# Group norm with linear attention: all loads in SyncE's queue, all stores in ScalarE's, and VectorE's results ahead of its transposes

## The edit

SyncE's queue now issues every load of images 2 to 15, in the order of the parts, each quarter behind the wait for its own store. ScalarE's queue issues every store except half of the last image's. Some of ScalarE's stores stand at other places between its copies, and its copy of q comes behind the second variance copy. The biases, gamma and bv are loaded once six of the first image's parts are in, and GpSimd's product of bv and ScalarE's wait for the small inputs come later. On TensorE the next image's first mean and variance products come earlier among the last sums. On VectorE the last two rounds of transposes come later, behind results, and the next image's statistics come in another order.

```diff
--- before.py
+++ after.py
@@ -251,16 +251,14 @@
             for c in range(PARTS):
                 for r in (0, 1):
                     load_part(sp, 0, c, r)
-                if c == 1:
-                    with nc.allow_non_contiguous_dma(reason="one bias per partition"):
-                        sp.dma_start(b_raw[0:D, :], bq.rearrange("(p a) -> p a", a=1)).then_inc(s_small, 16)
-                        sp.dma_start(b_raw[D:P, :], bk.rearrange("(p a) -> p a", a=1)).then_inc(s_small, 16)
-                        sp.dma_start(gamma_col[:, :], gamma.rearrange("(a n) -> a n", a=1).to_broadcast([P, 1]))\
-                            .then_inc(s_small, 16)
-                    sp.dma_start(bv_all[:, :], bv.rearrange("(a n) -> a n", a=1).to_broadcast([P, C]))\
-                        .then_inc(s_small, 16)
 
             sp.wait_ge(s_x[0][PARTS - 3], R * 16)
+            with nc.allow_non_contiguous_dma(reason="one bias per partition"):
+                sp.dma_start(b_raw[0:D, :], bq.rearrange("(p a) -> p a", a=1)).then_inc(s_small, 16)
+                sp.dma_start(b_raw[D:P, :], bk.rearrange("(p a) -> p a", a=1)).then_inc(s_small, 16)
+                sp.dma_start(gamma_col[:, :], gamma.rearrange("(a n) -> a n", a=1).to_broadcast([P, 1]))\
+                    .then_inc(s_small, 16)
+            sp.dma_start(bv_all[:, :], bv.rearrange("(a n) -> a n", a=1).to_broadcast([P, C])).then_inc(s_small, 16)
             sp.dma_start(Wv_nat, Wv.rearrange("(o p) c -> p o c", p=P)).then_inc(s_wv, 16)
             for c in range(PARTS):
                 if c == SCRATCH // PART:
@@ -268,14 +266,14 @@
                 for r in (0, 2, 1, 3):
                     load_part(sp, 1, c, r)
 
-            for p in range(IMAGES):
+            for p in range(2, IMAGES):
                 for c in range(PARTS):
-                    results_done(sp, p, c)
-                    for r in (0, 1):
-                        store_part(sp, p, c, r)
-                    if p + 2 < IMAGES:
-                        for r in (0, 1):
-                            load_part(sp, p + 2, c, r)
+                    for r in (2, 0, 3, 1):
+                        load_part(sp, p, c, r)
+            for c in range(PARTS):
+                results_done(sp, IMAGES - 1, c)
+                for r in (0, 1):
+                    store_part(sp, IMAGES - 1, c, r)
             for c in range(PARTS):
                 for r in range(R):
                     sp.wait_ge(s_y[c][r], IMAGES * 16)
@@ -380,10 +378,6 @@
             pool.wait_ge(s_wc, 1 + 1)
             deviations(0, 0)
             fold(0, 0)
-
-            pool.wait_ge(s_small, 4 * 16)
-            nc.gpsimd.tensor_scalar(bv_all[:, :], bv_all[:, :], all_n[:, 0:1], 1.0, ALU.mult, ALU.mult)\
-                .then_inc(s_bvn, 1)
             for p in range(IMAGES + 1):
                 first, tail = p == 0, p == IMAGES
                 if not first:
@@ -394,6 +388,11 @@
                     fold(p, 1)
                     pool.wait_ge(s_table, (p + 1) * BATCHES)
                     scaled_deviations(p)
+                if first:
+
+                    pool.wait_ge(s_small, 4 * 16)
+                    nc.gpsimd.tensor_scalar(bv_all[:, :], bv_all[:, :], all_n[:, 0:1], 1.0, ALU.mult, ALU.mult)\
+                        .then_inc(s_bvn, 1)
                 if not first:
                     for g in range(7, 12):
                         residual(p - 1, g)
@@ -508,13 +507,8 @@
 
             def store(p, c):
                 results_done(act, p, c)
-                for r in (2, 3):
+                for r in (2, 0, 3, 1) if p < IMAGES - 1 else (2, 3):
                     store_part(act, p, c, r)
-
-            def load(p, c):
-                if 1 < p < IMAGES:
-                    for r in (2, 3):
-                        load_part(act, p, c, r)
 
             for c in range(PARTS):
                 for r in (2, 3):
@@ -530,39 +524,37 @@
             last.then_inc(s_wc, 1)
             mean_taken(0, 0)
             variance_taken(0, 0)
-            act.wait_ge(s_small, 4 * 16)
             for p in range(IMAGES + 1):
                 first, tail = p == 0, p == IMAGES
                 stores = not first and not tail
                 if not first:
                     vk_copies(p - 1)
-                    load(p, PARTS - 1)
                 if not tail:
                     mean_taken(p, 1)
                 if stores:
                     store(p - 1, 0)
                 if not tail:
                     variance_taken(p, 1)
+                if stores:
+                    store(p - 1, 1)
+                if first:
+                    act.wait_ge(s_small, 4 * 16)
+                if not tail:
                     shifts_taken(p)
-                if stores:
-                    load(p + 1, 0)
-                    store(p - 1, 1)
                 if not tail:
                     bias_taken(p)
                     k_out(p, 0, 0)
                     k_out(p, 0, 1)
                     ksum_taken(p)
+                if stores:
+                    store(p - 1, 2)
+                if not tail:
                     kT_taken(p, 0, 0)
-                if stores:
-                    load(p + 1, 1)
-                    store(p - 1, 2)
-                if not tail:
                     kT_taken(p, 0, 1)
                 if stores:
                     for g in range(SLOTS0 + 2, SLOTS0 + 8, 2):
+                        store(p - 1, g // PART - 1)
                         take_out(p - 1, g)
-                        load(p + 1, g // PART - 2)
-                        store(p - 1, g // PART - 1)
                 if first:
                     for c in range(CC):
                         act.wait_ge(s_wt, 2 + c)
@@ -572,18 +564,17 @@
                     k_out(p, 1, 1)
                     kT_taken(p, 1, 0)
                 if stores:
-                    load(p + 1, PARTS - 3)
                     store(p - 1, PARTS - 2)
                 if p + 1 < IMAGES:
                     mean_taken(p + 1, 0)
                 if not tail:
                     kT_taken(p, 1, 1)
-                    q_out(p)
                 if stores:
-                    load(p + 1, PARTS - 2)
                     store(p - 1, PARTS - 1)
                 if p + 1 < IMAGES:
                     variance_taken(p + 1, 0)
+                if not tail:
+                    q_out(p)
                 if not tail:
                     sum_taken(p)
                 if tail:
@@ -784,21 +775,21 @@
                     output(p - 1, G - 2)
                 if not tail:
                     sum_pair(p, 1, 0)
-                    sum_pair(p, 1, 1)
-                if not first:
-                    output(p - 1, G - 1)
                 if p + 1 < IMAGES:
                     mean_product(p + 1, 0)
                 if not tail:
+                    sum_pair(p, 1, 1)
+                if not first:
+                    output(p - 1, G - 1)
+                if not tail:
                     sum_pair(p, 1, 2)
                     transpose_k(p, 1, 1)
-                    for i in range(3, 6):
-                        sum_pair(p, 1, i)
+                    sum_pair(p, 1, 3)
                 if p + 1 < IMAGES:
                     variance_product(p + 1, 0)
                 if not tail:
-                    sum_pair(p, 1, 6)
-                    sum_pair(p, 1, 7)
+                    for i in range(4, EACH):
+                        sum_pair(p, 1, i)
 
 
         @block.vector
@@ -913,25 +904,29 @@
                     q_out(p)
                 if not first:
                     result(p - 1, SLOTS0)
-                taken = 0
+                if p + 1 < IMAGES:
+                    statistics(p + 1, 0)
                 for v in range(FOURS):
                     if not first:
                         result(p - 1, SLOTS0 + 1 + 2 * v)
                     if p + 1 < IMAGES:
-                        statistics(p + 1, taken)
-                        taken += 1
+                        statistics(p + 1, 3 * v + (v == 0))
+                    if not tail and v < FOURS - 1:
+                        transpose_ahead(p, XTS + 2 * v)
                     if not first and v < FOURS - 1:
                         result(p - 1, SLOTS0 + 2 + 2 * v)
-                    if not tail:
-                        transpose_ahead(p, XTS + 2 * v)
+                    if not tail and v < FOURS - 1:
                         transpose_ahead(p, XTS + 2 * v + 1)
-                    if p + 1 < IMAGES:
-                        for _ in range(1 if v in (0, FOURS - 1) else 2):
-                            statistics(p + 1, taken)
-                            taken += 1
+                    if p + 1 < IMAGES and v < FOURS - 1:
+                        statistics(p + 1, 3 * v + 1 + (v == 0))
+                        if v > 0:
+                            statistics(p + 1, 3 * v + 2)
+                if not tail:
+                    transpose_ahead(p, EACH + XTS - 2)
                 if not first:
```

(11 more changed lines are left out.)

## What the kernel has to compute

```python
# x: (16, 512, 64, 64) f32; Wq, Wk: (64, 512); Wv: (512, 512); gamma: (1,)
def _gn(v, G=32, eps=1e-5):
    g = v.reshape(B, G, C // G, H, W)
    m = jnp.mean(g, axis=(2, 3, 4), keepdims=True)
    s = jnp.var(g, axis=(2, 3, 4), keepdims=True)
    return ((g - m) / jnp.sqrt(s + eps)).reshape(v.shape)

def _L0_conv_ref(x, Wq, bq, Wk, bk, Wv, bv, gamma):
    xf = x.reshape(b, c, n)
    q = jnp.einsum('bcn,dc->bdn', xf, Wq) + bq[None, :, None]
    k = jnp.einsum('bcn,dc->bdn', xf, Wk) + bk[None, :, None]
    v = jnp.einsum('bcn,oc->bon', xf, Wv) + bv[None, :, None]
    vk = jnp.einsum('bcn,bdn->bcd', v, k)
    out = jnp.einsum('bcd,bdn->bcn', vk, q)
    return gamma * out.reshape(b, c, h, w) + x

x = x + _L0_conv_ref(_gn(x), Wq, bq, Wk, bk, Wv, bv, gamma)
```

## The kernel as it stood

| | before |
|---|---|
| median of 3 runs | 1371.2 us (1365.91 to 1374.78) |
| the profiled execution's own time | 1368.83 us |
| its span in the trace | 1367.0 us |
| TensorE busy | 1184.9 us (87%) |
| VectorE busy | 930.1 us (68%) |
| GpSimd busy | 645.3 us (47%) |
| ScalarE busy | 291.2 us (21%) |
| mean granted TensorE clock | 0.957 |
| HBM traffic over the span | 198 GB/s |
| chain that ended last | PE 63%, DVE 12%, issue 9%, DMA 7%, POOL 5%, ACT 3% |

### One profiled run, no edit

The page is one execution under the profiler, slowest core; times in us unless marked ns, Lnnn a source line. Parts: engine busy times, 40 slices in busy tenths (PEclk is TensorE's granted clock), DMA queues, the critical chain, the costliest instruction groups (busy, mean ns, idle before and its releaser), DMA issues.

```text
span 1367.0 us, 25506 instructions
## 1 busy us (share of the span) xinstructions
PE 1184.9 (87%) x10260; PEld 422.1 (31%) x10260; DVE 930.1 (68%) x1139; ACT 291.2 (21%) x579; POOL 645.3 (47%) x1002
## 2 busy tenths in 40 slices
PE   0799989889898998979989898998979989898895
PEld 0333233333332323323332333323323332333321
DVE  4486866758677585776848667585775958667555
ACT  3222112222121221212211122221212221122220
POOL 0417255452744526355462545527355463645524
PEclk9999989999999999999999899999999999999998
DMA  9924948769495794948769486694958859487457
GB/s 244 233 62 139 263 131 237 217 175 260 131 255 169 202 275 129 257 143 235 229 170 259 124 243 204 183 270 122 265 148 237 241 149 264 143 239 208 105 143 246
DMA packets 83173, 271.70 MB, mean 199 GB/s; under 512 B 16752, under 2 KB 16752, under 8 KB 83056
## 3 DMA queue, kind: packets, MB, share of 16 engines
q1 hardware_dynamic: 43376, 140.02, 38.0%
q10 hardware_dynamic: 39680, 130.06, 32.6%
HBM read 135.79 MB, written 134.22 MB: 198 GB/s over the span
## 4 chain that ended last, share of the span: by engine, by line
PE 63%; DVE 12%; issue 9%; DMA 7%; POOL 5%; ACT 3%; SPq 1%; ACTq 0%; DVEq 0%; POOLq 0%
PE ps_p L657 33%; PE ps_ring L725 16%; PE ps_S L683 7%; DMA X<-in_x_dram 6%; DVE bn L836 5%; DVE X L885 4%; DVE xT L849 3%; POOL scale_a L336 2%; PE ps_S L708 2%; ACT k_rows L473 2%; PE ps_misc L668 2%; PE ps_ring L694 1%; PE ps_misc L637 1%; DMA out_dram<-X 1%; PE ps_S L702 1%
## 5 line engine op out<-in xcount | busy, mean ns | idle before, releaser
L657 PE MATMUL ps_p<-X,W_fold 32*128 32x512 f32 x4096 | 520.0, 632 | 17.7 <-POOL W_fold L342 17.7
L885 DVE TENSOR_TENSOR X<-ps_ring,X 128x1024 f32<-128x1024 f32 x201 | 245.5, 1222 | 248.8 <-PE ps_ring L725 248.8
L836 DVE BATCH_NORM_STATS2 bn<-X 128x6 f32<-128x512 f32 x512 | 316.7, 674 | 67.9 <-DMA X<-in_x_dram 67.8
L725 PE MATMUL ps_ring<-q_rows,VK 64*32 64x512 f32 x3936 | 279.0, 624 | 43.8 <-DVE X L885 39.8
L849 DVE STREAM_TRANSPOSE xT<-X 128x1024 f32<-128x1024 f32 x256 | 304.3, 1220 | 16.8 <-PE ps_S L683 16.8
L363 POOL TENSOR_SCALAR X<-X,scale_a,beta 128x1024 f32<-128x1024 f32 x256 | 301.7, 1192 | 13.4 <-issue 13.4
L657 PEld LDWEIGHTS ps_p<-X,W_fold 32*128 32x128 f32 x4096 | 198.0, 192 | 290.0 <-issue 266.4
L683 PE MATMUL ps_S<-xT,kT 128*64 128x512 f32 x1024 | 260.4, 626 | 1.0 <-ACT kT L486 0.7
L370 POOL TENSOR_TENSOR X<-k_rows,X 128x1024 f32<-128x1024 f32 x45 | 105.9, 2353 | 217.7 <-ACT k_rows L502 217.7
L336 POOL TENSOR_TENSOR scale_a<-gvar,minus_half 128x10 f32<-128x10 f32 (+1 forms) x32 | 52.8, 1649 | 129.1 <-ACT gvar L422 129.1
L725 PEld LDWEIGHTS ps_ring<-q_rows,VK 64*32 64x32 f32 x3936 | 45.7, 106 | 195.8 <-DVE X L885 117.2
(11 more groups left out here) (73 smaller groups left out, 467.5 us busy)
## 6 DMA issues: line engine op xcount, KB each, us to landing
X<-in_x_dram SPq DMA_DIRECT2D x272, 256.0 KB, 5.4
out_dram<-X SPq DMA_DIRECT2D x256, 256.0 KB, 3.6
out_dram<-X ACTq DMA_DIRECT2D x256, 256.0 KB, 5.7
X<-in_x_dram ACTq DMA_DIRECT2D x240, 256.0 KB, 4.7
X<-in_L_conv_Wv_dram SPq DMA_DIRECT2D x1, 1024.0 KB, 8.1
bv_all<-in_L_conv_bv_dram SPq DMA_DIRECT2D x1, 256.0 KB, 15.8
X<-in_L_conv_Wq_dram SPq DMA_DIRECT2D x1, 128.0 KB, 3.8
X<-in_L_conv_Wk_dram SPq DMA_DIRECT2D x1, 128.0 KB, 5.7
```

What stands on the lines that cost most here:

```text
L657: mm = nc.tensor.matmul(ps_p[:, r, :], W_fold[r * Q:(r + 1) * Q, g, :], X[p % 2][r * Q:(r + 1) * Q, g, h * TN:(h + 1) * TN], start=(g == 0 ...
L725: nc.tensor.matmul(banks[r * Q:(r + 1) * Q, h, :], VK[h * D:(h + 1) * D, g * Q:(g + 1) * Q], q_rows[p % 2][h * D:(h + 1) * D, r, :], start ...
L836: last = nc.vector.bn_stats(bn[:, g, h, :], X[p % 2][:, g, h * TN:(h + 1) * TN])
L885: nc.vector.tensor_tensor(y, out_banks(p, g), y, ALU.add).then_inc(s_done, 1)
```

## Expected

TensorE was taken to bound the kernel; 3.3 + 2.4 + 1.0 - 0.9 = 5.8 us for each of 14 images, 81 us off 1371, gave 1290 us, 8 times in 10 between 1264 and 1325.

## On the chip

The kernel now needs 8.0% less time.

| | before | after |
|---|---|---|
| median | 1368.56 us (4 runs, 1362.73 to 1374.78) | 1258.53 us (4 runs, 1257.57 to 1260.86) |
| span in the trace | 1367.0 us | 1256.0 us |
| TensorE busy | 1184.9 us | 1149.1 us |
| TensorE idle (span less busy) | 182.1 us | 106.9 us |
| mean granted TensorE clock | 0.957 | 0.996 |

The changed kernel takes 0.9198 times as long (95% interval 0.9152 to 0.9244), 110 us less. Predicted were 81 us less, 1290 us, with 1264 us as the lower bound. Of the 111 us of span, 182.1 - 106.9 = 75.2 us are idle time of TensorE that is gone, and 1184.9 - 1149.1 = 35.8 us are the same matmuls taking less time.

The account below looks back on a forecast made before the run.

Parts of the forecast that it names:

- The stall at the border: Between two images, TensorE stops at the mean product because ScalarE issues the next image's last loads late; 3.3 us an image won.
- The clock that the stall costs: After the border's stop the granted clock falls to 0.94, then 0.87, costing 3.4 us an image; 2.4 taken as won.
- What it costs: ScalarE's four stores ahead of its copies, and part 4's statistics asked for a round earlier at 97% DMA: 0.9 us lost.
- The end of an image: TensorE is idle 3.2 us there; variance product, results and ScalarE's variance copy move ahead, priced at 1 us won.
- The small inputs: At the run's start, loading them behind the first image is worth about 1 us, within the noise.
- When the loads would be in: Before the border, remaining stores and loads should be in by about 679, ahead of VectorE's request at 682.7.
- The strongest way to a slower kernel: In an image's second half, earlier statistics wait for loads and the clock falls: 7.5 us against 6.7, near 1386 us; 0.03.

## Afterwards

### Why the direction and the main mechanism were right and the size was too small

The main cause of the 110 us is one load. In the kernel before, ScalarE issued two quarters of the next image's last part only behind its copies of VK. With these two lines exchanged and nothing else touched the kernel took 1290.17 us instead of 1368.23, 78.1 us less, 71% of the measured gain. The prediction had this right. It fell 29 us short because it charged a cost that came to nothing in sum, and because it left the small inputs out.

- **The stall at the border (3.3 us an image, predicted).** Right. With the late load alone moved, TensorE's wait at the mean product fell from 72.0 to 25.6 us, 46.4 us over 14 images or 3.3 each. The Trainium skill, "DMA: Bandwidth & Descriptors", section "Anatomy of one DMA — SWDGE (gpsimd) path", says that a semaphore wait of a transfer happens on the sequencer that issues it, ahead of dispatch, and not in the DMA engines. The trace agrees in that the load was held on ScalarE's side, there behind a wait that was not its own: the copy of VK waited until 681.76, the load came at 681.81, and VectorE then stood 3.75 us for the data.
- **The clock that the stall costs (2.4 us an image, predicted).** Right in kind, and near in size. Behind the stall, 16 matmuls that take 2.00 us took 3.42, with a mean grant of 0.87, a mix of the level of 2.4 and that of 1.2 GHz. With the late load moved the mean grant of the run rose from 0.957 to 0.987 and TensorE's busy time fell by 35.3 us, 2.5 an image. The Trainium skill, "TensorE: Matmul & The Clock Gate", section "What's actually happening", describes a gate that halves the array's clock after idleness and restores it under sustained activity; the trace agrees in that the clock fell behind the border's idle time and no longer does there. The one image read had given 3.4 us, and the cut to 2.4 was not worked out, so that the size came out is in part luck. Both terms together were predicted as 5.7 us an image and measured as 78.1 / 14 = 5.6.
- **What it costs (0.9 us an image, predicted).** This is the step that failed most. The prediction took 0.9 x 14 = 12.6 us off, for ScalarE's four stores in a row and for statistics that are asked for earlier. Measured, the new queues and places of the stores cost nothing in sum: on top of the late load they gave 7.0 us more (1290.17 to 1283.15). The delay that it feared is there. ScalarE's four issues, 2.63 us long, end at 600.72, while TensorE had finished the output group at 599.4; ScalarE copies it out 1.4 us later, where that took 0.3 us in the kernel before, and TensorE then waits for k_rows, 14.7 us in all with the queues alone changed against 1.2. But in the same kernel the output groups' wait for VectorE's results fell by as much, from 37.7 to 24.2 us: one wait was exchanged for another that stood a little later in the same stretch. And the clock gained. With the late load alone moved it still fell in places, as to 0.57 for 4 us behind a wait of 2.26 us at an image's end; the mean grant of its six executions is 0.982 to 0.987, and with the new queues 0.993 to 0.996. The statistics did not cost either: VectorE's 10.3 us of waits for loads after are all at the start. Only on the old queues did the new order make them longer, from 67.8 to 105.5 us.
- **The end of an image (gain of 1.0 us, predicted).** The size was near. VectorE's and TensorE's new orders gave 16.5 us on the new queues (1283.15 to 1266.69), 1.2 an image, and 13.0 on the old ones, 0.9 an image. The price was taken without asking which waits stand there, so this too is partly luck. Gain and cost of this stretch together were predicted as 0.1 us an image and measured as (7.0 + 16.5) / 14 = 1.7. The waits say the same: those for results, W_fold and k_rows were 39.8 + 17.7 + 1.2 = 58.7 us before and are 6.4 + 10.9 + 16.3 = 33.6 after, 1.8 less an image.
- **The small inputs (about 1 us, predicted, called noise and left out of the sum).** The second mis-sized term. With them put back early in the changed kernel it took 1266.69 us against 1258.53, 8.2 us more, and the first scale_a began at 38.59 instead of 30.16 us. The trace of before showed it: bv took 15.8 us from issue to landing, gamma's 0.5 KB took 13.7, and VectorE stood 8.37 us for the third part of the first image.
- **When the loads would be in (3.7 us ahead of VectorE's request, predicted).** The margin was smaller. The last load is issued by 621.80 and the loads of that stretch land after 4.3 us in the median, so by this estimate at about 626.1, 1.2 us ahead of the statistics at 627.26. It was enough, but a faster kernel would meet this wait again.
- **The strongest way to a slower kernel (the second half of an image waits for its loads).** It did not come. In the image read the clock is 1.00 in all four windows, though the DMA is 84% and 93% busy in the two of its second half. The time given for this case does not follow from its terms either: 7.5 - 6.7 = 0.8 us more for each of 14 images on 1371 is 1382 us and not 1386.

| step | predicted us | measured us |
|---|---|---|
| late load (stall and clock) | 80 | 78.1 |
| queues and stores (the cost) | -12.6 | 7.0 |
| orders (the end of an image) | 14 | 16.5 |
| small inputs | 1, left out | 8.2 |
| sum | 81 | 109.8 |

What exactly keeps the clock up with the new queues is open. The end of an image has two shorter waits there instead of one long one, which fits, but no run changed that alone.

### What to carry to other kernels

When an engine issues transfers in between its own work, look at the instruction right ahead of each issue on the critical border: here a load stood behind a copy that it didn't need, for 5.6 us an image, and exchanging two lines gave most of what a rework of both queues gave. Before a new delay is charged as a cost, look for a wait that stands behind it in the same stretch: here 13.5 us of new waits took 13.5 us off an old one. And place tiny loads where nothing behind them is urgent: their bytes say nothing of what they cost.

### What was not expected of the hardware

- Three loads of 1 KB in all (one 4-byte element to a partition), issued between the second and the third part of the first image, delayed the first scale_a by 4.5 us. They take 11.4, 12.2 and 13.5 us to land there, and 5.4, 5.0 and 4.6 us behind the first image.
- bv's 256 KB, at the 323 GB/s of the changed kernel's start, would be 0.8 us by this estimate; its early load delayed the first scale_a by 4.0 us.
- The DMA share says nothing of this. In the window from 16 to 24 us the mean busy share of the DMA engines reads 1.03 to 1.05 in all four kernels, while they move 323 GB/s with all small inputs late, 295 with bv early, 289 with the tiny ones early, and 244 with all early.
